# Unpacking and scaling of the down matrix: taken out of the opening block, put at the head of the first tile of the first FFN

**Trace summary.** How to read it: one execution, slowest core, us unless ns; L and a number is a source line. 1 busy time by engine, 2 the same in 40 slices (tenths; PEclk the granted TensorE clock), 3 DMA queues, 4 the chain that set the end, 5 groups by cost and what they waited for, 6 DMA issues and landing times. The chain is left out here.

```text
span 1702.6 us, 24026 instructions
## 1 busy us (share of the span) xinstructions
PE 1607.4 (94%) x8268; PEld 745.1 (44%) x8268; DVE 1040.1 (61%) x1434; ACT 807.0 (47%) x1441; POOL 183.9 (11%) x198
## 2 busy tenths in 40 slices
PE   2999999999879999999999999999975999999998
PEld 1666565565413333333333333333323656566555
DVE  6565445343578888888888888888805333434312
ACT  2553322323127777777777777777761212121211
POOL 3122211202100002120000000000002110202000
PEclk9999999999869999999999999999986999999999
DMA  4221111122100001111101111101021002020000
GB/s 129 63 73 58 53 51 64 49 69 71 47 1 28 24 26 52 38 48 40 34 21 29 33 33 33 30 26 33 1 87 50 1 1 75 1 75 1 25 1 25
DMA packets 77535, 68.04 MB, mean 40 GB/s; under 512 B 30928, under 2 KB 61840, under 8 KB 77072
## 3 DMA queue, kind: packets, MB, share of 16 engines
q1 hardware_dynamic: 77456, 66.99, 12.8%
HBM read 42.96 MB, written 23.60 MB: 39 GB/s over the span
## 5 line engine op out<-in xcount | busy, mean ns | idle before, releaser
L1206 DVE TENSOR_REDUCE at_negmax<-at_max 128x1 f32<-128x1024 f32 x512 | 608.9, 1215 | 123.9 <-PE at_max L1414 118.9
L1340 ACT ACTIVATE at_prob<-at_s 128x512 f32<-128x512 f32 x990 | 538.4, 597 | 196.9 <-PE at_s L1445 196.4
L1445 PE MATMUL at_s<-deq 128*128 128x512 bf16 x990 | 308.5, 386 | 3.2 <-ACT at_prob L1340 2.7
L1414 PE MATMUL at_max<-deq 96*128 96x512 bf16 x1024 | 277.9, 391 | 15.8 <-DVE at_negmax L1206 10.6
L1455 PE MATMUL at_o<-at_prob,vst 128*32 128x512 f32 x2048 | 273.7, 606 | 3.9 <-ACT at_osb L1383 2.0
L1445 PEld LDWEIGHTS at_s<-deq 128*128 128x128 bf16 x990 | 81.8, 97 | 307.5 <-ACT at_prob L1340 275.1
L1414 PEld LDWEIGHTS at_max<-deq 96*128 96x128 bf16 x1024 | 97.5, 98 | 149.2 <-DVE at_negmax L1206 50.9
L1682 DVE SCALAR_TENSOR_TENSOR o_h<-o_up,up_scale,o_sil 128x512 f32<-128x512 f32 (+1 forms) x44 | 33.0, 750 | 177.0 <-PE o_up L1817 177.0
L1817 PE MATMUL o_up<-o_xT_hi,up_hi 128*128 128x512 f16 (+1 forms) x352 | 134.4, 382 | 1.4 <-DVE o_xT_lo L1671 1.4
L1817 PE MATMUL o_up<-o_xT_lo,up_hi 128*128 128x512 f16 (+1 forms) x352 | 134.0, 381 | 0.0
L1817 PE MATMUL o_up<-o_xT_hi,up_lo 128*128 128x512 f16 (+1 forms) x352 | 133.9, 381 | 0.0
(11 more groups left out here) (203 smaller groups left out, 1820.3 us busy)
## 6 DMA issues: line engine op xcount, KB each, us to landing
deq<-qparts SPq DMA_DIRECT2D x192, 64.0 KB, 2.2
qparts<-f_parts SPq DMA_DIRECT2D x12, 384.0 KB, 2.5
xin<-in_x SPq DMA_DIRECT2D x4, 1024.0 KB, 6.9
xres<-in_x SPq DMA_DIRECT2D x4, 1024.0 KB, 5.3
x<-xres SPq DMA_DIRECT2D x4, 1024.0 KB, 4.7
attn_out<-at_out SPq DMA_DIRECT2D x16, 256.0 KB, 2.6
deq<-kparts SPq DMA_DIRECT2D x96, 32.0 KB, 1.8
o_ain<-attn_out SPq DMA_DIRECT2D x3, 1024.0 KB, 7.3
```

Of the source, the lines that this page charges most:

```text
L1206: nc.vector.tensor_reduce(negmax[half][:, col:col + 1], max_bank[j % 2][:, :], AX.X, ALU.max, negate=True).then_inc(max_read, 1)
L1340: nc.scalar.activation(prob[n % 2][:, h, :], bank_of(s, wide), ACT.Exp).then_inc(exp_done, 1)
L1414: last = nc.tensor.matmul(max_bank[j % 2][:, half * TT:(half + 1) * TT], qst[i][0:SROWS, t // SUB, h, t % SUB * P:(t % SUB + 1) * P], kst[ ...
L1445: nc.tensor.matmul(bank_of(s, wide), kst[i][:, kt * P:(kt + 1) * P], qst[i][:, half, h, :], start=True, stop=True).then_inc(s_ready, 1)
```

**Timings so far.**

| | before |
|---|---|
| device time, median of 3 (lowest to highest) | 1703.91 us (1702.75 to 1707.26) |
| the profiled execution: time, span | 1704.49 us, 1702.6 us |
| mean granted TensorE clock | 0.976 |
| TensorE busy over the span | 1607.4 us (94%) |
| VectorE, ScalarE, GpSimd busy | 1040.1 us (61%), 807.0 us (47%), 183.9 us (11%) |
| TensorE busy in 0 to 30 us, 30 to 40, 40 to 50, 50 to 60 | 2.20, 7.37, 9.85, 8.96 us |
| TensorE busy in 60 to 125 us | 65.00 us |

**Computes.**

```python
def dequant_q40(w, s, out_features, in_features):
    msb = w >> 4
    lsb = (w & 15 ^ 8) - 8
    g = jnp.concatenate([msb, lsb], axis=1).reshape(-1, GROUP)      # GROUP = 64
    deq = g.astype(s.dtype) * s[:, None]
    return deq.reshape(out_features, in_features)

def ffn(x, w1, s1, w2, s2, w3, s3):                                 # dim 512, hidden 1376
    W1, W3 = dequant_q40(w1, s1, hidden, dim), dequant_q40(w3, s3, hidden, dim)
    W2 = dequant_q40(w2, s2, dim, hidden)                           # the down matrix
    a = jnp.einsum('bsd,hd->bsh', x, W1)
    b = jnp.einsum('bsd,hd->bsh', x, W3)
    return jnp.einsum('bsh,dh->bsd', silu(a) * b, W2)

x = x + 0.5 * ffn(layernorm(x), ...)
x = x + attention(layernorm(x), ...)      # 32 heads, 8 KV heads, head 16, sign-of-weight projections
x = x + 0.5 * ffn(layernorm(x), ...)
```

**Patch.** The eight unpacking instructions, the two casts and the four scalings of the down matrix leave `first_weights`. The same instructions are issued in the first FFN's block: by VectorE and ScalarE after the turned weight units 2 and 3 are copied and before `main(0)`, by GpSimd before its scaling of unit 4. VectorE now issues the eight unpackings in a row and then its two scalings. TensorE waits for all four pieces between `up(0, 0)` and the first `turn2`. The loads of `packed2` and its scales are issued after those of units 2 and 3 instead of before them. `packed2` and `gscale2` now live through the first FFN; six of that block's temporaries (`raw`, `fin`, `neg`, `parts`, `stats`, `mv`) are laid over `packed2`, which is read for the last time before they are first written.

```diff
--- before.py
+++ after.py
@@ -123,6 +123,7 @@
 WRING = 3
 UNITS_UP = 2 * HC
 FIT_LINKS = 5
+PIECES, ON_POOL = 4, 2
 PR = HID * 4 // (2 * GROUP)
 
 
@@ -158,6 +159,38 @@
         self.par_ready, self.row_ready, self.row_stored, self.row_back, self.o_stored = (sem(n) for n in (
             "par_ready", "row_ready", "row_stored", "row_back", "o_stored"))
         self.row_chain = sem("row_chain")
+        self.packed2, self.gscale2 = sb("packed2", [P, PR, GROUP], I32), sb("gscale2", [P, PR, 2], F32)
+        self.packed2_ready, self.nib2_ready, self.nib2_float, self.deq2_ready = (sem(n) for n in (
+            "packed2_ready", "nib2_ready", "nib2_float", "deq2_ready"))
+        self.deq2 = W["deq2"].rearrange("p (r h c) -> p r h c", h=2, c=GROUP)
+        self.deq2_int = W["deq2"].bitcast(I32).rearrange("p (r h c) -> p r h c", h=2, c=GROUP)
+        self.pieces = [slice(PR * i // PIECES, PR * (i + 1) // PIECES) for i in range(PIECES)]
+
+    def unpack2(self, nc, i):
+
+        r = self.pieces[i]
+        if i == 0:
+            nc.vector.wait_ge(self.packed2_ready, 32)
+        nc.vector.tensor_scalar(self.deq2_int[:, r, 0, :], self.packed2[:, r, :], 4, None, ALU.arith_shift_right)
+        nc.vector.tensor_scalar(self.deq2_int[:, r, 1, :], self.packed2[:, r, :], 28, 28, ALU.arith_shift_left,
+                                ALU.arith_shift_right).then_inc(self.nib2_ready, 1)
+
+    def to_float2(self, nc, i):
+
+        nc.scalar.wait_ge(self.nib2_ready, i + 1)
+        nc.scalar.copy(self.deq2[:, self.pieces[i]], self.deq2_int[:, self.pieces[i]]).then_inc(self.nib2_float, 1)
+
+    def scale2(self, eng, i):
+
+        if i < ON_POOL:
+            eng.wait_ge(self.nib2_float, i + 1)
+        else:
+            eng.wait_ge(self.nib2_ready, i + 1)
+        r, n = self.pieces[i], self.pieces[i].stop - self.pieces[i].start
+        source = self.deq2 if i < ON_POOL else self.deq2_int
+        eng.tensor_tensor(self.deq2[:, r].rearrange("p r h c -> p (r h) c"), source[:, r].rearrange("p r h c -> p (r h) c"),
+                          self.gscale2[:, r].rearrange("p r h -> p (r h)").unsqueeze(2).to_broadcast([P, 2 * n, GROUP]),
+                          ALU.mult).then_inc(self.deq2_ready, 1)
 
     def load(self, sp, u):
 
@@ -297,29 +330,13 @@
         sb = lambda n, s, d: c.enter_context(nc.sbuf_tensor(n, s, d))
         bank = [c.enter_context(nc.psum_tensor(f"prep_bank{i}", [P, TT], F32)) for i in range(2)]
         ident = W["ident"]
-        packed2, gscale2 = sb("packed2", [P, PR, GROUP], I32), sb("gscale2", [P, PR, 2], F32)
         gmax, gfit = sb("gscale_max", [P, 2 * HC], F32), sb("gscale_fit", [P, 2 * HC], F32)
-        deq2 = W["deq2"].rearrange("p (r h c) -> p r h c", h=2, c=GROUP)
-        deq2_int = W["deq2"].bitcast(I32).rearrange("p (r h c) -> p r h c", h=2, c=GROUP)
         xin = W["xin"]
         stats, mv = sb("prep_stats", [P, SUB, 6], F32), sb("prep_mv", [P, SUB, 2], F32)
         ve, rstd, tmp = (sb(f"prep_{n}", [P, SUB], F32) for n in ("ve", "rstd", "tmp"))
         gtail_set, gscale_loaded, gscale_ready = (sem(n) for n in ("gtail_set", "gscale_loaded", "gscale_ready"))
-        packed2_ready, nib2_ready, nib2_float, deq2_ready = (sem(n) for n in (
-            "packed2_ready", "nib2_ready", "nib2_float", "deq2_ready"))
         ident_zero, ident_ready, pool_chain = (sem(n) for n in ("ident_zero", "ident_ready", "prep_pool"))
         x_ready, stats_ready, rstd_ready, xn_ready = (sem(f"prep_{n}") for n in ("x_ready", "stats_ready", "rstd_ready", "xn_ready"))
-        PIECES = 4
-        pieces = [slice(PR * i // PIECES, PR * (i + 1) // PIECES) for i in range(PIECES)]
-        ON_POOL = 2
-
-        def scale_piece(eng, i):
-
-            r, n = pieces[i], pieces[i].stop - pieces[i].start
-            source = deq2 if i < ON_POOL else deq2_int
-            eng.tensor_tensor(deq2[:, r].rearrange("p r h c -> p (r h) c"), source[:, r].rearrange("p r h c -> p (r h) c"),
-                              gscale2[:, r].rearrange("p r h -> p (r h)").unsqueeze(2).to_broadcast([P, 2 * n, GROUP]),
-                              ALU.mult).then_inc(deq2_ready, 1)
 
         block = c.enter_context(nc.Block())
 
@@ -334,11 +351,11 @@
                     sp.dma_start(q.gscale[0:HTAIL, w, HC - 1, :], q.s_view[w][(HC - 1) * P:HID, :]).then_inc(gscale_loaded, 16)
             for u in range(2):
                 q.load(sp, u)
-            sp.dma_start(packed2.rearrange("p r c -> p (r c)"),
-                         io["w2"].rearrange("(p r) c -> p (r c)", p=P)).then_inc(packed2_ready, 16)
-            sp.dma_start(gscale2.rearrange("p r h -> p (r h)"), io["s2"].rearrange("(p g) -> p g", p=P)).then_inc(packed2_ready, 16)
             for u in range(2, RING):
                 q.load(sp, u)
+            sp.dma_start(q.packed2.rearrange("p r c -> p (r c)"),
+                         io["w2"].rearrange("(p r) c -> p (r c)", p=P)).then_inc(q.packed2_ready, 16)
+            sp.dma_start(q.gscale2.rearrange("p r h -> p (r h)"), io["s2"].rearrange("(p g) -> p g", p=P)).then_inc(q.packed2_ready, 16)
 
         @block.gpsimd
         def _(pool):
@@ -353,9 +370,6 @@
             pool.wait_ge(gscale_ready, 1)
             for u in range(2):
                 q.scale(nc, u)
-            for i in range(ON_POOL):
-                pool.wait_ge(nib2_float, i + 1)
-                scale_piece(nc.gpsimd, i)
             for u in range(2, RING):
                 q.scale(nc, u)
 
@@ -377,28 +391,15 @@
             for u in range(2):
                 q.unpack(nc, u)
             normalise_rows(nc, dve, xin, mv, rstd, rstd_ready, 1, xn_ready)
-            dve.wait_ge(packed2_ready, 32)
-            for i, r in enumerate(pieces):
-                nc.vector.tensor_scalar(deq2_int[:, r, 0, :], packed2[:, r, :], 4, None, ALU.arith_shift_right)
-                nc.vector.tensor_scalar(deq2_int[:, r, 1, :], packed2[:, r, :], 28, 28, ALU.arith_shift_left,
-                                        ALU.arith_shift_right).then_inc(nib2_ready, 1)
-                if i == 1:
-                    for u in range(2, RING):
-                        q.unpack(nc, u)
+            for u in range(2, RING):
+                q.unpack(nc, u)
             for u in range(2):
                 q.low_part(nc, u, bank[u])
-            for i in range(ON_POOL, PIECES):
-                dve.wait_ge(nib2_ready, i + 1)
-                scale_piece(nc.vector, i)
-            dve.wait_ge(deq2_ready, PIECES)
 
         @block.scalar
         def _(act):
             for u in range(2):
                 q.to_float(nc, u)
-            for i in range(ON_POOL):
-                act.wait_ge(nib2_ready, i + 1)
-                nc.scalar.copy(deq2[:, pieces[i]], deq2_int[:, pieces[i]]).then_inc(nib2_float, 1)
             for u in range(2):
                 q.high_part(nc, u, bank[u])
             for u in range(2, RING):
@@ -466,16 +467,20 @@
         S = lambda n: sem(f"f1_{n}")
         pb = lambda n: c.enter_context(nc.psum_tensor(f"f1_{n}", [P, TT], F32))
         up_bank, y_bank, x_bank = [pb(f"up{w}") for w in range(2)], [pb(f"y{s}") for s in range(SUB)], [pb(f"x{i}") for i in range(2)]
+        room = q.packed2.rearrange("p r c -> p (r c)").bitcast(F32)
         xin, xres = W["xin"], W["xres"]
         xT_hi, xT_lo = sb("xT_hi", [P, DC, TT], F16), sb("xT_lo", [P, DC, TT], F16)
         sil, h = sb("sil", [P, TT], F32), sb("h", [P, TT], F32)
         h_hi = [sb(f"h_hi{i}", [P, TT], F32R) for i in range(2)]
         h_lo = [sb(f"h_lo{i}", [P, TT], F32R) for i in range(2)]
-        stats, mv = sb("stats", [P, SUB, 6], F32), sb("mv", [P, SUB, 2], F32)
+        FREE_AT = 3 * TT + 3 * TT // 2
+        stats = room[:, FREE_AT:FREE_AT + 6 * SUB].rearrange("p (s n) -> p s n", s=SUB)
+        mv = room[:, FREE_AT + 6 * SUB:FREE_AT + 8 * SUB].rearrange("p (s n) -> p s n", s=SUB)
         ve, rstd, tmp = sb("ve", [P, SUB], F32), sb("rstd", [P, SUB], F32), sb("tmp", [P, SUB], F32)
         zT_hi, zT_lo = sb("zT_hi", [P, DC, TT], F16), sb("zT_lo", [P, DC, TT], F16)
-        raw, fin, neg, rest = (sb(n, [P, TT], F32) for n in ("raw", "fin", "neg", "rest"))
-        parts = sb("parts", [P, 3, TT], BF16)
+        raw, fin, neg = (room[:, i * TT:(i + 1) * TT] for i in range(3))
+        parts = room[:, 3 * TT:3 * TT + 3 * TT // 2].bitcast(BF16).rearrange("p (a t) -> p a t", a=3)
+        rest = sb("rest", [P, TT], F32)
         vt = sb("vt", [P, NKV, SUB, 2 * HD], F32)
 
         xin_ready, xres_ready, out_stored = S("xin_ready"), S("xres_ready"), W["x1_stored"]
@@ -609,6 +614,8 @@
                         third_part(z, u)
 
             pool.sem_inc(part3_done, FREE)
+            for i in range(ON_POOL):
+                q.scale2(nc.gpsimd, i)
             for u in range(RING, UNITS_UP):
                 if u == 2 * RSTD_STEP:
                     rstd_of(1, 0)
@@ -766,6 +773,10 @@
             xT_low(0)
             for w in range(2):
                 q.low_part(nc, 2 + w, x_bank[w])
```

(7 more changed lines are left out.)

**After the run.** New time over old: 0.9975, so close to no change.

The changed kernel takes 1699.73 us (median of 11 runs, 1698.03 to 1703.03) against 1704.68 us for the kernel before in the same comparison (1701.78 to 1707.26). The ratio is 0.9975, 95% interval 0.9967 to 0.9983: faster by 0.25%, some 4 to 5 us. The profiled execution of the changed kernel took 1702.45 us: four of its eleven executions took 1702.35 to 1703.03 us, the other seven 1698.03 to 1699.74 us, and the profile is of one of the four.

A forecast was written before the change was run, and what follows sets the result against it. The prediction took VectorE's queue as the bound until the first tile starts at 31.48 us, then TensorE. Its terms, 11.7 - 5.3 - 1.4 = 5.0 us faster, gave 1699.0 us, range 1695.5 to 1703.5.

The forecast's parts named there:

- The opening block: Before the first tile: without the down matrix, its start moves from 31.5 to about 19.8 us, 11.7 us removed.
- The new wait: Head of the first tile: after `up(0, 0)` TensorE waits some 5.3 us; first `turn2` starts at about 37.2 us.
- The clock: Behind the wait: first turns and `up(0, 1)` at half rate, about 2.5 us less 1.1 us of covered waits: 1.4 us.
- The rival of the forecast: Behind the wait: clock stays at 0.50 for long, 20 us at half rate cost 10 us, about 1707.5 us; slower, chance 0.06.

**Why the prediction was right, and the price that it missed.**

The kernel before prepares the down matrix W2 (unpack, cast, scale) in an opening block, and the change puts that work on VectorE and GpSimd beside the first tile's first products with W1 and W3, `up(0, 0)`. The forecast was 1699.0 us, 5.0 us faster, in a range of 1695.5 to 1703.5 us. Measured were 1699.73 against 1704.68 us, ratio 0.9975 (0.9967 to 0.9983). The forecast summed three terms: a shorter opening block, less a new wait of TensorE, less a slow clock behind that wait. Its total came out close in part because its errors cancel: the opening block gave 0.3 us more than forecast, the wait cost 0.9 us more, and the slow clock cost 0.3 us less.

**The opening block: 11.7 us forecast, 11.98 us measured.** The first tile's first matmul started at 31.48 us before and at 19.50 us after. The forecast read rightly that VectorE's queue ended the block before and that GpSimd's scaling of units 2 and 3 (a unit is 128 rows of W1 or W3) would end it after (at 19.1 us; it was 19.00 us). But it put all of the gain down to the down matrix, and that reading was wrong. It counted 0.9 us for VectorE's unpacking of units 2 and 3 after the change and did not ask why the same four instructions filled 5.2 us before it. VectorE's own work on the down matrix in the block is 5.6 us of unpacking and 3.1 us of scaling, 8.7 us. Another 4.4 us were a collision: VectorE's unpacking of units 2 and 3 stood still while GpSimd scaled two pieces of the down matrix. From 18.06 to 23.28 us the kernel before ran four instructions that take 0.8 us in the changed kernel. The two long ones lasted 2.34 and 2.63 us and each ended within 0.2 us of one of GpSimd's scalings of 2.33 and 2.60 us; no load was under way then. The sum is 8.7 + 4.4 = 13.1 us, less 1.2 us by which GpSimd now ends the block after VectorE: 11.9 us.

**The new wait: 5.3 us forecast, 6.25 us measured.** This is the term that was mis-sized. The work in front of the down matrix's first turn (its transposition on TensorE) was taken to be 8.7 us of VectorE's queue; it took 10.1 us (27.64 to 37.74 us), because the first of VectorE's scalings stood still for 1.4 us behind GpSimd's (it lasted 3.01 us, the second 1.61 us). As the queue reached this work 0.6 us earlier than forecast (27.64 instead of 28.2 us), the turn came 0.6 us later than forecast (37.80 instead of 37.2 us), and TensorE was ready for it 0.2 us earlier. The forecast held only that GpSimd would be done in time, not that VectorE could not run beside it. With all four scalings on VectorE and none on GpSimd they took 6.09 us, 1.5 us each, where the collided pair took 4.54 us. In that kernel the turn started at 39.49 us, 1.7 us later than in the changed one, since the collision costs less than the two extra scalings. The Trainium skill, "SBUF — State Buffer", section "SBUF: two separate sides", says that VectorE and GpSimd share one pair of ports as an exclusive lock which VectorE wants in a two-port mode or with two SBUF inputs (against a GpSimd instruction that reads SBUF), and that the loser is blocked for the whole instruction. By that rule, the traces agree in both places: unpackings of 0.28 us lasted 2.34 and 2.63 us, and a scaling of 1.6 us lasted 3.01 us.

**The clock: 1.4 us forecast, 1.1 us measured.** TensorE stood idle for 6 us, the granted clock went to 0.50 (1.2 GHz), and the turns and nine of the 24 matmuls of the next products, `up(0, 1)`, ran slowly until about 43 us: 1.97 us for eight turns instead of 1.04 us, 0.43 us from one matmul to the next instead of 0.22 us. From the down matrix's first turn to the first product with it, it is 9.52 us, against 8.42 us in the kernel before: 1.1 us. With matmuls put into the gap the clock stayed at 1.00, and the same way took 8.06 us, 1.5 us less than in the changed kernel; the two measures differ because two waits for GpSimd's scaling, which the slow TensorE hides, are 1.2 us in the kernel before and 0.8 us with the gap filled. So the forecast had both parts right: a gap ahead of attention (4.32 us) after which the clock is at 0.50, and the waits that a slow TensorE covers. The rival of the forecast, a low clock for tens of microseconds, did not happen: behind this gap TensorE had nothing to wait for and the clock was back after 5 us, while at the start of attention, where TensorE kept waiting for VectorE between its matmuls, it stayed low for 40 us. That the waits make this difference is argued; no run shows it. The Trainium skill, "TensorE: Matmul & The Clock Gate", section "What's actually happening", says that the array's clock has these two states and that the chip sets them by how busy the array has been. The trace agrees: 0.50 after a stretch without a matmul, 1.00 again after a dense one, and no fall when the gap was filled.

**The sum.** At the down matrix's first turn the lead was 5.83 us (43.63 to 37.80 us). That is the 11.98 us of the opening block less the wait of 6.25 us, with 0.1 us gained on the way to it. About 1.1 us went to the half clock, net of 1.2 us of waits that disappeared, and 4.73 us were left at the first product with the down matrix (52.05 to 47.32 us) and 4.69 us at attention's first matmul (455.79 to 451.10 us). TensorE had no new idle time between those two.

**The main cause.** The gain is mostly the end of a collision between two engines, which cost 4.4 us of the opening block; work hidden beside TensorE is the smaller part. In the kernel before, with only the order in the opening block changed so that units 2 and 3 go ahead of the down matrix, attention began 3.30 us earlier and the time was 1699.43 us, ratio 0.9974 (0.9964 to 0.9985), as fast as the change within what can be measured. There the four unpackings took 0.8 us instead of 5.2 us, with 0.7 us of a new collision in VectorE's scalings. Moving the down matrix behind `up(0, 0)` took 8.7 us of VectorE's work out of the block and put 10.1 us into a place where VectorE was idle for only some 4 us (3.98 us, until TensorE's first products were there for it to work on). The rest became TensorE's wait. With the preparation left out altogether, attention began 6.54 us earlier than in the changed kernel (1691.57 us, ratio to the kernel before 0.993): that much of its cost is still on the path. Whether the further 1.39 us of lead that the move has in the traces (4.69 less 3.30 us) shows in the time stays open: the two intervals are some 3 us wide, and some 0.5 us of it comes from three matmuls that ran slowly at the start of `up(0, 0)` in the reordered kernel's profiled execution, against one in the kernel before.

**What to carry to other kernels.**

Before crediting a move with the work that it takes away, compare each instruction in the stretch with the same instruction elsewhere: a 0.28 us instruction that lasts 2.3 us, beside an instruction of the other engine that ends with it, is a collision, and a new order within the block may end it without a move. Moved work is hidden only as far as its engine was idle at the new place (here 4 of 10 us), and its partner on the other engine comes along with it. Where the rest turns into a gap on TensorE, add the half clock behind it (1.1 us here).

**What the runs showed of the hardware that was not expected.**

The collision spares some instructions. VectorE's unpacking of 704 elements took 0.87 to 0.88 us with GpSimd's scaling beside it and without, as the changed kernel's timeline shows; GpSimd's scaling ran from 29.90 to 34.73 us:

```profile
30.03 0.88 DVE L174 TENSOR_SCALAR deq<-packed 128x704 int32<-128x704 int32 x1
...
32.41 0.87 DVE L175 TENSOR_SCALAR deq<-packed 128x704 int32<-128x704 int32 x1
```

The low parts, which read PSUM, are spared too: two take 1.27 us at 16.50 us in the changed kernel, beside GpSimd's scaling from 16.96 us on, and 1.27 us in the kernel before, at 26.46 us, with GpSimd idle. And the same unpacking of 640 elements takes 0.48 us, little more than half of the 0.87 us for 704: from one to the next it is 0.40 us for 10 rows and 0.80 us for 11 rows, so that a piece of 10 rows runs at 1.8 times the rate. The Trainium skill, "VectorE: DVE Perf Modes", section "What auto-detection actually checks", says that a one-source instruction gets the mode with both ports where the outermost dimensions of its operands in SBUF are both even or equal. By that rule, the pieces of 10 rows get the mode. For those of 11 rows it depends on how the source counts: source and destination have 11 rows each, which are equal, but the source's rows touch, and taken as one row of 704 elements it is neither equal to 11 nor are both even. The 0.87 us fit the second reading alone, and by it the slow form would be the one that escapes the lock. No other number of rows was tried, so this is argued and not shown.
